# Adding gathered rows by TensorE in two spline stages, and a norm by ln and exp in the third

## The chip, the cores and the metric

One core of one Trainium2 chip runs the kernel. The metric is the device time of one execution in microseconds (us), taken as the median of several runs; one further execution was recorded by the hardware profiler. The engines are TensorE (PE in the profile, PEld for its weight loads), VectorE (DVE), ScalarE (ACT), GpSimd (POOL) and SyncE (SP). The program is written with explicit semaphores: every engine has its own list of instructions, worked off in order, and waits are written by hand.

## The reference

Four graph layers on 100000 nodes and 50000 edges with 32 features, each behind a layer norm and relu, each added to its input. The change lies in the third layer, two spline convolutions with ELU. Cut to what matters:

```python
def spline_conv(x, edge_index, basis, wi, weight, root, bias):
    xW = jnp.einsum('ni,kio->nko', x, weight)
    msg = jnp.zeros((src.shape[0], weight.shape[2]), dtype=x.dtype)
    for s in range(S):                       # S = 8 corners
        msg = msg + basis[:, s, None] * xW[src, wi[:, s]]
    out = jax.ops.segment_sum(msg, dst, num_segments=n)
    out = out / jnp.clip(deg, 1.0)[:, None]
    return out + x @ root + bias
h = jax.nn.elu(spline_conv(h, ..., w1, root1, b1))
h = jax.nn.elu(spline_conv(h, ..., w2, root2, b2))
x = x + h
h = jnp.maximum(_layernorm(x), 0.0)          # (x - m) / sqrt(v + 1e-05)
```

## The kernel before

The kernel works on edges sorted by destination, padded to 392 columns on 128 partitions; a chunk is 8 columns, so each stage has 49 chunks (`g.NCH`). A stage (a `Phase`) makes messages for its edges, sums them by segment in a scan, writes the sums to a table in DRAM, and ends with `seg.mend`, a last DMA from POOL that carries sums over partition seams. The next stage's gathers from that table stand behind that DMA in POOL's list, so stages follow each other strictly. Inside a stage POOL issues, for each chunk, eight indirect DMAs (`gather_from`, L1015), 128 rows of 32 floats each, into one of three ring buffers. The three spline stages are `conv1_edges`, `conv2_edges` (the "second") and `conv3_edges` (the "third"); the change touches the last two and the helper class `Turned`.

`Turned` computes `x @ root` for a chunk of 16 blocks of 32 features (8 for the source side, held in `S`, and 8 for the destination side, loaded into `din`): TensorE transposes into PSUM (`turn`, L2204), ScalarE copies to SBUF (`flatten`, L2211), TensorE multiplies by the root matrix into one of two PSUM banks `psD` (`multiply`, L2221). The ring holds the 16 matching rows of neighbour sums.

Second stage, in order of each engine's list:

- VectorE: `front(c)` waits for the ring and for `tn.done`, adds `psD` and ring into `agg` (L2341) and releases both (`tn.used`, `expo`). `back(c)` forms ELU from `e` and `agg` (L2348 into `S`, L2351 into `yd`) and then the widened `hz` (L1979). The loop runs `back(c)`, `front(c+1)`, then weighs chunk c-1: four products (L1987), four reductions (L1993), a scan (L1916).
- ScalarE: relu and exp (L2315, L2317) of `agg(c+1)`, then `tn.flatten(c+2)`, after the two copies of `hzT` (L2042).
- TensorE: `sp_.turn(c,0)`, product piece 2 of chunk c-1, `sp_.turn(c,1)`, piece 3 of c-1, `tn.turn(c+2)`, pieces 0 and 1 of c, `tn.multiply(c+2)`. A turn is L2019 or L2204, a piece L2032.
- POOL and SP reuse a ring buffer when `tn.used` says that `front` has read it.

Third stage:

- VectorE: `add(c)` (L2507, then `r` = max(agg,0)-1, L2510), `variance(c-1)` (L2514), `centre(c)` (L2518 to L2526: ELU, residual, mean, centred rows), `finish(c-1)` (scaling, the edge message, scan).
- ScalarE: exp of `agg(c)` (L2486), sqrt of the variance of chunk c-1 (L2489), square of the centred rows of c (L2492), `tn.flatten(c+1)` and `et.flatten(c+1)`.
- TensorE: `tn.turn(c)`, `et.turn(c)` (L2379), `tn.multiply(c)`, `et.multiply(c)` (L2392).

`Turned.multiply` already takes a `bias`: it then opens the PSUM bank with a matmul of a row of ones with the bias row, 512 columns wide, and lets the four root matmuls accumulate on it.

Of the kernel before, what the change touches and what calls it, by code (L numbers as in the profile page):

```python
# [12 lines left out]
P = 128  # L13
D = 32
# [2176 lines left out]
class Turned:  # L2191
# [21 lines left out]
    def multiply(self, pe, c, w, bias=None):  # L2213
        g, o = self.g, self.psD[c % 2]
        pe.wait_ge(self.flat, c + 1)
        if c >= 2:
            pe.wait_ge(self.used, c - 1)
        if bias is not None:
            pe.matmul(o[:, :], g.ones[0:1, :], over(bias, 1, 2 * CH), start=True, stop=False, skip_group_check=True)
        for q in range(4):  # L2220
            ins = pe.matmul(o[:, q * P:(q + 1) * P], self.aT[c % 2][:, q * P:(q + 1) * P], w[:, :], start=bias is None,  # L2221
                            stop=bias is None, skip_group_check=bias is not None)
        ins.then_inc(self.done, 1)
# [17 lines left out]
def conv2_edges(g, B, rows_b, W01, S, QB, table, onto):  # L2241

    N2, NR = 2 * CH, 3
    with Phase(g, "c2") as ph:
        lk, expo, below, exped, new = (ph.sem(n) for n in ("lk", "expo", "below", "exped", "new"))
# [4 lines left out]
        agg, e = ph.sb2("agg", [P, N2, D]), ph.sb("e", [P, N2, D])  # L2250
# [6 lines left out]
        @block.gpsimd  # L2257
        def _(pool):
            for c in range(g.NCH):
                if c >= NR:  # L2260
                    pool.wait_ge(tn.used, c - NR + 1)
                gather_from(g, pool, table, QB, ring[c % NR], c, 0, got[c % NR])
            retire(g)
            seg.mend(pool)

        @block.sync
        def _(sp):
            def load(c):
# [63 lines left out]
        def _(v):  # L2332
# [3 lines left out]
            def front(c):  # L2336
                pd = tn.psD[c % 2][:, :].rearrange("p (t f) -> p t f", f=D)
                v.wait_ge(got[c % NR], 16 * CH * (c // NR + 1))
                v.wait_ge(mgot[c % NR], 16 * (c // NR + 1))
                v.wait_ge(tn.done, c + 1)  # L2340
                link(v.tensor_tensor(agg[c % 2][:, :, :], pd, ring[c % NR][:, :, :], ALU.add))  # L2341
                v.sem_inc(tn.used, 1)
                v.sem_inc(expo, 1)

            def back(c):
                cols = slice(c * CH, (c + 1) * CH)
                v.wait_ge(exped, c + 1)
                link(v.scalar_tensor_tensor(S[:, cols, :], e[:, 0:CH, :], -1.0, agg[c % 2][:, 0:CH, :], ALU.add, ALU.max))  # L2348
                if c >= 2:
                    v.wait_ge(kept[c % 2], 16 * (c // 2))  # L2350
                v.scalar_tensor_tensor(yd[c % 2][:, :, :], e[:, CH:N2, :], -1.0, agg[c % 2][:, CH:N2, :], ALU.add, ALU.max).then_inc(new, 1)  # L2351
                sp_.widen(v, c, S[:, cols, :], rows_b[:, cols, 1:4])

            front(0)
            for c in range(g.NCH + 1):
                if c < g.NCH:
                    back(c)
                if c + 1 < g.NCH:
                    front(c + 1)
# [45 lines left out]
def conv3_edges(g, B, rows_b, S, QB, table, onto):  # L2405

    N2, NR = 2 * CH, 3
    with Phase(g, "c3") as ph:
        lk, expo, exped, new = ph.sem("lk"), ph.sem("expo"), ph.sem("exped"), ph.sem("new")
        centred, squared, act_in, act_out, xread = ph.sem("centred"), ph.sem("squared"), ph.sem("ln_in"), ph.sem("ln_out"), ph.sem("xread")  # L2410
        got, dgot, mgot = ([ph.sem(f"{n}{i}") for i in range(NR)] for n in ("got", "dgot", "mgot"))
# [4 lines left out]
        agg, e, r = ph.sb("agg", [P, N2, D]), ph.sb("e", [P, N2, D]), ph.sb("r", [P, N2, D])  # L2416
        x3, xc, sq = ph.sb2("x3", [P, N2, D]), ph.sb2("xc", [P, N2, D]), ph.sb("sq", [P, N2, D])
# [6 lines left out]
        def _(pool):  # L2424
            for c in range(g.NCH):
                if c >= NR:
                    pool.wait_ge(tn.used, c - NR + 1)
# [4 lines left out]
        def _(sp):  # L2432
# [6 lines left out]
            def load_d(c):  # L2439
                if c >= NR:  # L2440
                    sp.wait_ge(tn.turned, c - NR + 1)
                    sp.wait_ge(tn.used, c - NR + 1)
# [24 lines left out]
        def _(pe):  # L2467
            for c in range(g.NCH):
# [3 lines left out]
                tn.multiply(pe, c, g.root[1])  # L2472
                et.multiply(pe, c, 0)
            seg.carry(pe)

        @block.scalar
        def _(act):
# [3 lines left out]

            ahead(0)
            for c in range(g.NCH + 1):
                if c < g.NCH:
                    act.wait_ge(expo, c + 1)
# [13 lines left out]
        def _(v):  # L2499
            link = Link(v, lk)  # L2500

            def add(c):
                cols, pd = slice(c * CH, (c + 1) * CH), tn.psD[c % 2][:, :].rearrange("p (t f) -> p t f", f=D)
                v.wait_ge(got[c % NR], 16 * CH * (c // NR + 1))
                v.wait_ge(mgot[c % NR], 16 * (c // NR + 1))
                v.wait_ge(tn.done, c + 1)
                link(v.tensor_tensor(agg[:, :, :], pd, ring[c % NR][:, :, :], ALU.add))  # L2507
                v.sem_inc(tn.used, 1)
                v.sem_inc(expo, 1)
                link(v.tensor_scalar(r[:, :, :], agg[:, :, :], 0.0, -1.0, ALU.max, ALU.add))  # L2510

# [16 lines left out]
            def finish(c):  # L2528
                cols = slice(c * CH, (c + 1) * CH)
                v.wait_ge(act_out, c + 1)  # L2530
                link(v.reciprocal(rs[:, :], sd[:, :]))
                if c >= 2:
# [5 lines left out]
                                            ALU.max, ALU.mult))  # L2538
                et.message(v, link, c, S, seg, mm)

            for c in range(g.NCH + 1):
                if c < g.NCH:
                    add(c)
# [636 lines left out]
```

## Time and profile before

| what | value |
|---|---|
| median of 3 runs | 5967.79 us (5964.92 to 5974.21) |
| profiled execution, its own time | 5934.39 us |
| span of its instructions | 5932.3 us |
| mean granted TensorE clock | 0.788 of full |
| busy: PE, DVE, ACT, POOL | 39%, 72%, 28%, 74% |
| second spline stage, first gather to the next stage's first | 3242.8 to 3783.3 us |
| third spline stage, the same | 3783.3 to 4309.8 us |

The time of the profiled execution is its span and 2.1 us around it. Busy shares are means over stages with different limits, so the two stages are read by themselves: which engine waits for which, and how long one chunk takes on each. The clock is given as a share of TensorE's full 2.4 GHz; the engine runs at one of two levels, 1.00 or 0.50, and a value between is a mix of the two.

### The profile page before, as it was taken

Reading aid. Unit: us, or ns where it says so; the run is one execution under the profiler, and the core shown is the slowest. Engines: PE = TensorE matmul, PEld = TensorE weight load, DVE = VectorE, ACT = ScalarE, POOL = GpSimd, SP = SyncE. Lnnn points to the kernel's source line nnn. Section 1 sums busy time; section 2 is a strip of 40 time slices with the busy share of each in tenths; the row PEclk is TensorE's granted clock in tenths of the full one; section 3 lists DMA queues with packets and bytes.
Section 4 is the critical chain, followed back from the end, with each engine's and each line's share of the span. In section 5 each row is a group of like instructions: output and inputs, shape, how many; then the busy total and the mean of one; then the engine's idle time right before and its main releaser. Section 6 shows DMA issues by size and latency. Waiting matters only on the chain. (4 is left out here: it accounts for less than half of the span.)

```text
span 5932.3 us, 40170 instructions
## 1 busy us (share of the span) xinstructions
PE 2323.1 (39%) x8143; PEld 1486.2 (25%) x8143; DVE 4272.1 (72%) x8279; ACT 1674.4 (28%) x3087; POOL 4384.8 (74%) x4331
## 2 busy tenths in 40 slices
PE   0000000000655551004666777533367767775231
PEld 0000000000522220003444556433234434433110
DVE  9999997899488869836998788677756756763110
ACT  0000000222422241212332333355545545552000
POOL 7777777777777747777776777577677767775777
PEclk9999999999966675556887888756589889896555
DMA  1111111111377631433443334466545545553110
GB/s 46 29 32 37 28 28 32 24 26 25 84 120 126 110 70 52 129 90 83 108 108 90 57 67 63 69 105 100 96 81 88 87 70 89 85 90 74 48 50 18
DMA packets 641274, 417.06 MB, mean 70 GB/s; under 512 B 358465, under 2 KB 591764, under 8 KB 640263
## 3 DMA queue, kind: packets, MB, share of 16 engines
q0 software_dynamic: 138736, 87.60, 18.1%
q1 hardware_dynamic: 481724, 292.72, 17.0%
q10 hardware_dynamic: 20570, 34.17, 1.6%
q8 instruction: 69, 1.13, 0.1%
q14 instruction: 175, 1.43, 0.1%
HBM read 229.23 MB, written 187.55 MB: 70 GB/s over the span
## 5 line engine op out<-in xcount | busy, mean ns | idle before, releaser
L1015 POOL DMA_INDIRECT gin_ring<-tab,QB x784 | 791.5, 1010 | 242.6 <-issue 238.4
L1015 POOL DMA_INDIRECT c_ring<-tab,QB x784 | 772.0, 985 | 243.4 <-issue 238.4
L2032 PE MATMUL c_psU<-spline,c_hzT 97*128 97x288 f32 x1568 | 551.0, 500 | 234.9 <-DVE c_V L1987 228.2
L1741 POOL DMA_INDIRECT nodes<-H,a_out x392 | 404.5, 1032 | 161.7 <-issue 119.3
L1015 POOL DMA_INDIRECT sort_ring<-xe_tab,b_place x392 | 423.9, 1081 | 122.6 <-issue 119.2
L1015 POOL DMA_INDIRECT sort_ring<-in_x_dram,sort_raw x392 | 416.3, 1062 | 119.8 <-issue 119.2
L2955 POOL DMA_INDIRECT out_dram<-out_rowr,b_out x392 | 387.5, 988 | 142.1 <-issue 119.2
L1015 POOL DMA_INDIRECT c_ring<-a_tab,b_place x392 | 394.1, 1005 | 121.3 <-issue 109.1
L1015 POOL DMA_INDIRECT l_ring<-agg_tab,QA x392 | 393.9, 1005 | 120.6 <-issue 120.6
L1015 POOL DMA_INDIRECT l_ring<-in_x_dram,a_own x376 | 370.6, 986 | 118.7 <-issue 114.3
L2032 PEld LDWEIGHTS c_psU<-spline,c_hzT 97*128 97x128 f32 x1568 | 340.3, 232 | 365.4 <-issue 203.3
L1987 DVE TENSOR_TENSOR c_V<-c_psU,W 128x576 f32<-128x576 f32 x392 | 287.7, 755 | 102.8 <-PE c_psU L2032 68.2
L3024 DVE TENSOR_TENSOR out_rowr<-out_y,out_xin 128x256 f32<-128x256 f32 x49 | 20.9, 426 | 382.4 <-DMA out_dram<-out_rowr,b_out 382.2
L1993 DVE TENSOR_REDUCE c_T<-c_V 128x64 f32<-128x576 f32 x392 | 283.9, 746 | 0.0
L2221 PE MATMUL c_psD<-root,c_aT 128*128 128x128 f32 x784 | 156.1, 362 | 312.3 <-ACT c_aT L2211 312.3
L2221 PEld LDWEIGHTS c_psD<-root,c_aT 128*128 128x128 f32 x784 | 140.6, 263 | 338.7 <-ACT c_aT L2211 333.8
L2042 ACT COPY c_hzT<-c_psT 96x512 f32<-96x512 f32 x196 | 112.3, 582 | 334.8 <-PE c_psT L2019 334.3
L300 DVE TENSOR_TENSOR sort_x<-sort_x 98x512 f32<-98x512 f32 (+1 forms) x315 | 189.4, 601 | 10.8
L301 DVE TENSOR_TENSOR sort_x<-sort_x 98x512 f32<-98x512 f32 (+1 forms) x315 | 189.3, 601 | 10.8
L243 PE MATMUL sort_w_psc<-sort_w_w2c,sort_w_rb1w 64*128 64x32 f32 x2 | 0.6, 409 | 489.9 <-DVE sort_w_rb1w L236 489.9
L444 PE MATMUL sort_jps<-ident,sort_jedge 128*2 128x128 f32 x4 | 1.0, 405 | 482.6 <-DVEq L527 482.6
L2019 PE MATMUL c_psT<-ident,c_hz 128*96 128x128 f32 x784 | 156.0, 351 | 74.2 <-DVE c_hz L1979 73.5
(609 smaller groups left out, 7934.2 us busy)
## 6 DMA issues: line engine op xcount, KB each, us to landing
a_tab<-l_rows SPq DMA_DIRECT2D x49, 468.0 KB, 3.2
tab<-c_rows SPq DMA_DIRECT2D x147, 128.0 KB, 2.0
x_lin<-c_ring SPq DMA_DIRECT2D x49, 256.0 KB, 3.2
c_din<-dst_lin SPq DMA_DIRECT2D x98, 128.0 KB, 2.7
c_ring<-tab SPq DMA_DIRECT2D x98, 128.0 KB, 2.9
c_ring<-tab,QB POOLq DMA_INDIRECT x784, 3.6
dst_lin<-c_yd SPq DMA_DIRECT2D x98, 128.0 KB, 2.9
c_xin<-x_lin SPq DMA_DIRECT2D x98, 128.0 KB, 4.0
```

The costliest lines, as they stand in the source:

```text
L300: link(v.tensor_tensor(lo, x, y, ALU.min))
L301: link(v.tensor_tensor(hi, x, y, ALU.max))
L1015: pool.indirect_dma_start(out=ring[:, at + j, :], out_offset=None, in_=table, in_offset=bass.IndirectOffsetOnAxis(ap=idx[:, w:w + 1], axis ...
L1741: pool.indirect_dma_start(out=g.nodes2, out_offset=bass.IndirectOffsetOnAxis(ap=A.out[:, w:w + 1], axis=0), in_=Z[:, w, :], in_offset=None ...
L1987: v.tensor_tensor(self.V[n % 3][:, :, :, :], self.psU[i % 2][:, :, 0:288].rearrange("p t (o j) -> p t o j", j=9), over(self.W01[:, at:at + ...
L1993: v.tensor_reduce(self.seg.into(c)[:, 2 * i:2 * i + 2, :], self.V[n % 3][:, :, :, :], AX.X, ALU.add).then_inc(self.added, 1)
L2019: ins = pe.transpose(self.psT[n % self.nT][0:3 * D, t * P:(t + 1) * P], self.hz[c % 2][:, 4 * u + t, :, :].rearrange("p k f -> p (k f)"), ...
L2032: ins = pe.matmul(self.psU[i % 2][:, t, 0:288], self.hzT[c % 2][:, (2 * i + t) * P:(2 * i + t + 1) * P], w[:, :, :].rearrange("p o j -> p ...
L2042: act.copy(self.hzT[c % 2][0:3 * D, u * 512:(u + 1) * 512], self.psT[n % self.nT][0:3 * D, :]).then_inc(self.flat, 1)
L2221: ins = pe.matmul(o[:, q * P:(q + 1) * P], self.aT[c % 2][:, q * P:(q + 1) * P], w[:, :], start=bias is None, stop=bias is None, skip_grou ...
L2955: pool.indirect_dma_start(out=out, out_offset=bass.IndirectOffsetOnAxis(ap=B.out[:, w:w + 1], axis=0), in_=rowr[c % NB][:, j, :], in_offse ...
L3024: v.tensor_tensor(rowr[c % NB][:, :, :], y[c % 2][:, :, :], xin[c % NL][:, :, :], ALU.add).then_inc(made, 1)
```

## The change

In the second and third stages `tn.multiply` is called with a row of zeros as bias, so it opens the bank with a 512-column matmul, and a new TensorE step `gather_in` multiplies the ring, 512 columns wide, by the identity and accumulates it into the same bank. `tn.done` now stands behind that step, and POOL and SP wait for `tn.done` in place of `tn.used`. The VectorE adds L2341 and L2507 are gone; ScalarE and VectorE read the sum from `psD`. In the third stage ELU is written as max(psD, min(exp,1)-1), so `r` moves behind the exp, `variance` has no `add` ahead of it, and the norm's factor comes from ScalarE as exp(-0.5 ln(v+eps)) in place of sqrt and a reciprocal on VectorE; a table set that holds both functions is loaded once ahead.

```diff
@@ class Turned
-        ins.then_inc(self.done, 1)
+        if bias is None:
+            ins.then_inc(self.done, 1)
+
+    def gather_in(self, pe, c, ring):
+        rows = ring[:, :, :].rearrange("p t f -> p (t f)")
+        pe.matmul(self.psD[c % 2][:, :], self.g.ident[:, :], rows, start=False, stop=True, skip_group_check=True).then_inc(self.done, 1)
@@ conv2_edges
-                    pool.wait_ge(tn.used, c - NR + 1)
+                    pool.wait_ge(tn.done, c - NR + 1)
...
-                    sp.wait_ge(tn.used, c - NR + 1)
+                    sp.wait_ge(tn.done, c - NR + 1)
...
+            def gathered(c):
+                pe.wait_ge(got[c % NR], 16 * CH * (c // NR + 1))
+                pe.wait_ge(mgot[c % NR], 16 * (c // NR + 1))
+                tn.gather_in(pe, c, ring[c % NR])
             for c in range(2):
                 turn(c)
-                tn.multiply(pe, c, g.root[0])
+                tn.multiply(pe, c, g.root[0], g.zerow[0:1, 0:D])
+            gathered(0)
...
                 sp_.multiply(pe, c, (0, 1), g.spline[1])
+                if c + 1 < g.NCH:
+                    gathered(c + 1)
                 if c + 2 < g.NCH:
-                    tn.multiply(pe, c + 2, g.root[0])
+                    tn.multiply(pe, c + 2, g.root[0], g.zerow[0:1, 0:D])
...
-                act.wait_ge(expo, c + 1)
+                act.wait_ge(tn.done, c + 1)
...
-                act.activation(e[:, :, :], agg[c % 2][:, :, :], ACT.Relu, scale=-1.0).then_inc(below, 1)
+                act.activation(e[:, :, :], tn.psD[c % 2][:, :].rearrange("p (t f) -> p t f", f=D), ACT.Relu, scale=-1.0).then_inc(below, 1)
...
-                link(v.tensor_tensor(agg[c % 2][:, :, :], pd, ring[c % NR][:, :, :], ALU.add))
...
+                v.wait_ge(new, c + 1)
+                v.sem_inc(tn.used, 1)
                 sp_.widen(v, c, S[:, cols, :], rows_b[:, cols, 1:4])
@@ conv3_edges
-                tn.multiply(pe, c, g.root[1])
+                tn.multiply(pe, c, g.root[1], g.zerow[0:1, 0:D])
                 et.multiply(pe, c, 0)
+                pe.wait_ge(got[c % NR], 16 * CH * (c // NR + 1))
+                pe.wait_ge(mgot[c % NR], 16 * (c // NR + 1))
+                tn.gather_in(pe, c, ring[c % NR])
...
+            act.preload_act_table_set("natural_log_exp_and_others")
...
-                    act.activation(e[:, :, :], agg[:, :, :], ACT.Exp).then_inc(exped, 1)
+                    act.wait_ge(tn.done, c + 1)
+                    if c:
+                        act.wait_ge(tn.used, c)
+                    act.activation(e[:, :, :], tn.psD[c % 2][:, :].rearrange("p (t f) -> p t f", f=D), ACT.Exp).then_inc(exped, 1)
                 if c:
                     act.wait_ge(act_in, c)
-                    act.activation(sd[:, :], var[:, :], ACT.Sqrt, bias=g.eps[:, :], scale=1.0 / D).then_inc(act_out, 1)
+                    act.activation(lnv[:, :], var[:, :], ACT.Ln, bias=g.eps[:, :], scale=1.0 / D).then_inc(lns, 1)
+                    act.wait_ge(lns, c)
+                    if c > 1:
+                        act.wait_ge(scaled, c - 1)
+                    act.activation(rs[:, :], lnv[:, :], ACT.Exp, scale=-0.5).then_inc(act_out, 1)
...
-                link(v.scalar_tensor_tensor(agg[:, :, :], e[:, :, :], 1.0, r[:, :, :], ALU.min, ALU.add))
+                link(v.tensor_scalar(r[:, :, :], e[:, :, :], 1.0, -1.0, ALU.min, ALU.add))
+                link(v.tensor_tensor(agg[:, :, :], tn.psD[c % 2][:, :].rearrange("p (t f) -> p t f", f=D), r[:, :, :], ALU.max))
+                v.sem_inc(tn.used, 1)
...
-                link(v.reciprocal(rs[:, :], sd[:, :]))
```

## Rows read from the trace of the kernel before

**Rows 1.** Second stage, waits of POOL and VectorE: total us, times, longest.

```profile
POOL c_ring L1015 <- issue: 119.5, 392, 0.3
...
DVE c_agg L2341 <- DMA c_ring<-tab,QB: 23.4, 4, 10.3
```

**Rows 2.** Third stage, waits of POOL, VectorE and ScalarE, same columns.

```profile
POOL c_ring L1015 <- issue: 119.2, 391, 0.3
...
DVE c_agg L2507 <- DMA c_ring<-tab,QB: 130.5, 46, 18.1
...
ACT c_sq L2492 <- DVE c_xc L2526: 104.2, 49, 3.3
```

**Rows 3.** Groups by line, second then third stage: busy us, mean ns | idle.

```profile
L1015 POOL DMA_INDIRECT c_ring<-tab,QB x394 | 388.7, 987 | 124.5 <-issue 119.5 <-POOLq L99 5.1
...
L2489 ACT ACT_TABLE_LOAD x48 | 61.6, 1283 | 0.8
```

**Rows 4.** Stretches: length; PE, PEld, DVE, ACT, POOL busy (count); clock; DMA share, GB/s.

```profile
3235.00:3785.00 550.00, 402.56 (x1769) 308.68 (x1770) 429.28 (x742) 174.43 (x296) 391.41 (x396) 0.81 0.37 60
3775.00:4320.00 545.00, 197.00 (x740) 161.65 (x740) 363.08 (x792) 264.07 (x392) 396.20 (x403) 0.56 0.60 98
3501.17:3512.71 11.54, 8.95 (x33) 6.68 (x32) 8.85 (x16) 3.56 (x6) 8.79 (x9) 0.70 0.33 58
3512.71:3521.75 9.04, 7.09 (x43) 5.72 (x42) 8.66 (x16) 3.47 (x6) 6.92 (x7) 1.00 0.40 73
```

**Rows 5.** Timeline, second stage, one chunk: start, length (us), engine, line, operation.

```profile
3516.26 1.21 PE L2032 MATMUL c_psU<-spline,c_hzT 97*128 97x288 f32 x4 [1.11 <-DVE c_V L1987]
...
3517.30 0.60 PE L2019 MATMUL c_psT<-ident,c_hz 128*96 128x128 f32 x4
...
3517.74 1.14 PE L2032 MATMUL c_psU<-spline,c_hzT 97*128 97x288 f32 x4
...
3518.43 0.63 ACT L2315 ACTIVATE c_e<-c_agg 128x512 f32<-128x512 f32 x1
...
3519.09 0.63 ACT L2317 ACTIVATE c_e<-c_e 128x512 f32<-128x512 f32 x1
3519.15 2.11 PE L2032 MATMUL c_psU<-spline,c_hzT 97*128 97x288 f32 x8
...
3519.62 0.57 ACT L2211 COPY c_aT<-c_psA 128x512 f32<-128x512 f32 x1
...
3521.09 1.06 PE L2221 MATMUL c_psD<-root,c_aT 128*128 128x128 f32 x8
```

**Rows 6.** Timeline, stage after the third: matmuls of 512 columns (two instructions each).

```profile
4323.90 1.11 PE L2824 MATMUL gin_psA<-ident,gin_agg 128*128 128x128 f32 x4 [13.04 <-DVEq L2906]
...
4326.65 3.65 PE L2626 MATMUL gin_nps<-gin_nxT,center 128*128 128x512 f32 x4
...
4357.79 1.98 PE L2626 MATMUL gin_nps<-gin_nhT,w 128*128 128x512 f32 x4
```

**Rows 7.** Timeline, end of the second stage, VectorE's last `front` and `back`.

```profile
3753.07 0.68 DVE L2341 TENSOR_TENSOR c_agg<-c_psD,c_ring 128x512 f32<-128x512 f32 x1
...
3760.46 0.40 DVE L2348 SCALAR_TENSOR_TENSOR S<-c_e,c_agg 128x256 f32<-128x256 f32 x1
```

**Rows 8.** Timeline, third stage, one chunk and the start of the next.

```profile
4001.67 0.69 DVE L2507 TENSOR_TENSOR c_agg<-c_psD,c_ring 128x512 f32<-128x512 f32 x1 [2.09 <-DMA c_ring<-tab,QB]
...
4002.55 0.63 ACT L2486 ACTIVATE c_e<-c_agg 128x512 f32<-128x512 f32 x1 [0.99 <-DVEq L2509]
4002.61 0.47 DVE L2510 TENSOR_SCALAR c_r<-c_agg 128x512 f32<-128x512 f32 x1 [0.24 <-DVE c_agg L2507]
...
4004.44 0.69 DVE L2522 TENSOR_TENSOR c_x<-c_agg,c_xin 128x512 f32<-128x512 f32 x1
...
4008.09 2.08 PE L2221 MATMUL c_psD<-root,c_aT 128*128 128x128 f32 x8 [6.10 <-ACT c_aT L2211]
...
4010.81 0.64 PE L2204 MATMUL c_psA<-ident,S 128*128 128x128 f32 x2
```

More of the change, by code:

```diff
@@ L2244, in conv2_edges @@
     with Phase(g, "c2") as ph:
-        lk, expo, below, exped, new = (ph.sem(n) for n in ("lk", "expo", "below", "exped", "new"))
+        lk, below, exped, new = (ph.sem(n) for n in ("lk", "below", "exped", "new"))
         got, dgot, mgot = ([ph.sem(f"{n}{i}") for i in range(NR)] for n in ("got", "dgot", "mgot"))
@@ L2249, in conv2_edges @@
         din = [ph.sb(f"din{i}", [P, CH, D]) for i in range(NR)]
-        agg, e = ph.sb2("agg", [P, N2, D]), ph.sb("e", [P, N2, D])
+        e = ph.sb("e", [P, N2, D])
         yd = ph.sb2("yd", [P, CH, D])
@@ L2334, in _ @@
             sp_.fill(v)
[L2336 to L2340, printed above, removed]
-                link(v.tensor_tensor(agg[c % 2][:, :, :], pd, ring[c % NR][:, :, :], ALU.add))
-                v.sem_inc(tn.used, 1)
-                v.sem_inc(expo, 1)
             def back(c):
-                cols = slice(c * CH, (c + 1) * CH)
+                cols, pd = slice(c * CH, (c + 1) * CH), tn.psD[c % 2][:, :].rearrange("p (t f) -> p t f", f=D)
                 v.wait_ge(exped, c + 1)
-                link(v.scalar_tensor_tensor(S[:, cols, :], e[:, 0:CH, :], -1.0, agg[c % 2][:, 0:CH, :], ALU.add, ALU.max))
+                link(v.scalar_tensor_tensor(S[:, cols, :], e[:, 0:CH, :], -1.0, pd[:, 0:CH, :], ALU.add, ALU.max))
                 if c >= 2:
                     v.wait_ge(kept[c % 2], 16 * (c // 2))
-                v.scalar_tensor_tensor(yd[c % 2][:, :, :], e[:, CH:N2, :], -1.0, agg[c % 2][:, CH:N2, :], ALU.add, ALU.max).then_inc(new, 1)
+                v.scalar_tensor_tensor(yd[c % 2][:, :, :], e[:, CH:N2, :], -1.0, pd[:, CH:N2, :], ALU.add, ALU.max).then_inc(new, 1)
+                v.wait_ge(new, c + 1)
+                v.sem_inc(tn.used, 1)
                 sp_.widen(v, c, S[:, cols, :], rows_b[:, cols, 1:4])
-            front(0)
             for c in range(g.NCH + 1):
@@ L2357, in _ @@
                     back(c)
-                if c + 1 < g.NCH:
-                    front(c + 1)
                 if c:
@@ L2408, in conv3_edges @@
     with Phase(g, "c3") as ph:
-        lk, expo, exped, new = ph.sem("lk"), ph.sem("expo"), ph.sem("exped"), ph.sem("new")
+        lk, lns, exped, new = ph.sem("lk"), ph.sem("lns"), ph.sem("exped"), ph.sem("new")
         centred, squared, act_in, act_out, xread = ph.sem("centred"), ph.sem("squared"), ph.sem("ln_in"), ph.sem("ln_out"), ph.sem("xread")
+        scaled = ph.sem("scaled")
         got, dgot, mgot = ([ph.sem(f"{n}{i}") for i in range(NR)] for n in ("got", "dgot", "mgot"))
@@ L2416, in conv3_edges @@
         agg, e, r = ph.sb("agg", [P, N2, D]), ph.sb("e", [P, N2, D]), ph.sb("r", [P, N2, D])
+        lnv = ph.sb("lnv", [P, N2])
         x3, xc, sq = ph.sb2("x3", [P, N2, D]), ph.sb2("xc", [P, N2, D]), ph.sb("sq", [P, N2, D])
@@ L2426, in _ @@
                 if c >= NR:
-                    pool.wait_ge(tn.used, c - NR + 1)
+                    pool.wait_ge(tn.done, c - NR + 1)
                 gather_from(g, pool, table, QB, ring[c % NR], c, 0, got[c % NR])
@@ L2441, in load_d @@
                     sp.wait_ge(tn.turned, c - NR + 1)
-                    sp.wait_ge(tn.used, c - NR + 1)
+                    sp.wait_ge(tn.done, c - NR + 1)
                 sp.dma_start(din[c % NR][:, :, :], lin(g, g.dst_lin, c)).then_inc(dgot[c % NR], 16)
@@ L2484, in _ @@
                 if c < g.NCH:
-                    act.wait_ge(expo, c + 1)
-                    act.activation(e[:, :, :], agg[:, :, :], ACT.Exp).then_inc(exped, 1)
+                    act.wait_ge(tn.done, c + 1)
+                    if c:
+                        act.wait_ge(tn.used, c)
+                    act.activation(e[:, :, :], tn.psD[c % 2][:, :].rearrange("p (t f) -> p t f", f=D), ACT.Exp).then_inc(exped, 1)
                 if c:
                     act.wait_ge(act_in, c)
-                    act.activation(sd[:, :], var[:, :], ACT.Sqrt, bias=g.eps[:, :], scale=1.0 / D).then_inc(act_out, 1)
+                    act.activation(lnv[:, :], var[:, :], ACT.Ln, bias=g.eps[:, :], scale=1.0 / D).then_inc(lns, 1)
[3 more added lines that the diff above has]
+                    act.activation(rs[:, :], lnv[:, :], ACT.Exp, scale=-0.5).then_inc(act_out, 1)
                 if c < g.NCH:
@@ L2500, in _ @@
             link = Link(v, lk)
[L2502 to L2510, printed above, removed]
             def variance(c):
@@ L2538, in finish @@
                                             ALU.max, ALU.mult))
+                v.sem_inc(scaled, 1)
                 et.message(v, link, c, S, seg, mm)
             for c in range(g.NCH + 1):
-                if c < g.NCH:
-                    add(c)
                 if c:
```

## The prediction, made before the changed kernel ran

> **What bounds the kernel now.** I first read the waits by engine inside each of the two stages, because the page's busy shares mix stages. In both, POOL waits for nothing but its own issue [rows 1, 2], so the indirect gathers run from the first to the last without a pause. One gather costs 0.987 us busy and 119.5/392 = 0.305 us of issue [rows 1, 3], 1.292 us together, and eight make a chunk: 10.33 us. That is the pace of both stages: 49 chunks, about 506 of each stage's 527 to 540 us. The second view is VectorE's waits. In the third stage its add waits for the gather in 46 of 49 chunks, 130.5 us in all [rows 2]: VectorE has some 2.7 us of slack per chunk there. In the second it waits only 4 times [rows 1]: the loop through VectorE and TensorE runs at nearly the same pace as the gathers. The third view, the stretches, shows why that is a balance of two halves: a chunk at full clock takes 9.04 us, the one before it with clock 0.70 takes 11.54 [rows 4], and their mean is 10.29. So removing VectorE work can buy nothing in the steady part of either stage. What can change the time is a loop that grows past 10.33 us per chunk, and the tails after the last gather.
>
> **The change, part by part.**
>
> The new matmuls. A 512-column matmul is two instructions. Four instructions take 1.98 us at the full level and 3.65 at the low one [rows 6], so one such matmul is 0.99 or 1.83 us. Each chunk gets two, the zero-row one and `gather_in`.
>
> Second stage. `gather_in(c+1)` stands on TensorE between pieces 0, 1 and `tn.multiply(c+2)`. Its wait for the ring holds back `tn.multiply(c+2)`, the turns of chunk c+1 and pieces 2 and 3 of chunk c, for which VectorE's products wait. More important, `tn.multiply(c+2)` needs `tn.flatten(c+2)`, which stands on ScalarE behind relu and exp of c+1, and these now wait for `gather_in(c+1)`. Before, they hung on VectorE's add and ran beside the pieces. So a ring of waits closes on TensorE alone. From the start of `gather_in` at full clock: 0.99 for itself, 0.05 to ScalarE, 0.66 for relu and 0.53 for exp (3518.43 to 3519.09 to 3519.62), 0.57 copy, 0.05 back [rows 5]: 2.85, of which TensorE stands idle 1.86. Then the zero row 0.99, the root matmuls 0.90 (1.06 less the 0.16 by which a successor starts early, as the turn of 0.60 is followed after 0.44), three turns of 0.44, pieces of 1.04, 0.97 and 1.94 for two [rows 5]: 5.27. The sum is 2.85 + 0.99 + 0.90 + 5.27 = 10.01 us, 0.3 below the gather pace. VectorE, with 8.66 busy less the add of 0.68 [rows 4, 7] and a new wait of about 0.1 ahead of `hz`, isn't late in it. The cover is thin: a low-clock stretch adds half its length where TensorE is busy. The nearest rows give the two ends: no low stretch (10.01, hidden), or the mix of before, where the chunk at 0.70 is low for 11.54 x 0.30/0.50 = 6.9 us and every second chunk is like it [rows 4]: 3.46 us lost in two chunks, 1.73 per chunk, 11.7 us. The clock fell before in chunks with several gaps of TensorE; the new order has one gap of 1.86 and is otherwise packed, so I sit near the lower end: a quarter of that, 10.44 us. The lag is then 48 x 0.11 = 5 us, with ends 0 and 48 x 1.37 = 66.
>
> The second stage's tail. After the last gather VectorE ran its last add, then all of chunk 46's weighing, and only 7.39 us later `back(48)` [rows 7]. Now `back(48)` stands right behind chunk 46's weighing, done earlier, and starts 0.99 + 0.05 + 0.66 + 0.63 + 0.06 = 2.39 us after `gather_in(48)`. That saves 5.0, and up to 2 more since the add stood behind `hz`. I take 6. Second stage: -1 us (ends -7 and +60).
>
> Third stage. Here the ring is longer: `gather_in(c)`, exp(c), `centre(c)`, square(c), `tn.flatten(c+1)`, `tn.multiply(c+1)`, `et.multiply(c+1)`, `gather_in(c+1)`. Before, it ran from the add at 4001.67 to the root matmuls at 4008.09 and their end near 4010.2, 8.5 us [rows 8], well under 10.33. Now: `gather_in` 0.99 or 1.83; to exp 0.05 and exp 0.63; 0.10 to VectorE; `r`, now behind the exp, 0.50 (its 0.47 and a step); the max from PSUM and the release, 0.90 (the add to `r` took 0.94); from the residual add at 4004.44 to TensorE's start at 4008.09, 3.65 [rows 8]. That is 5.83 off TensorE. Then zero row 0.99 or 1.83, and root and edge matmuls 2.72 at the low level (4008.09 to 4010.81) [rows 8], half that, 1.36, at full. All at full: 5.83 + 3.34 = 9.17, hidden. All at low: 5.83 + 6.38 = 12.21. Which of them? This stage is granted 0.56 [rows 4], its root matmuls take 2.08 us where the second stage's take 1.06 [rows 5, 8], and they follow 6.10 us of idleness. The new ring still leaves TensorE idle for about 5 us per chunk, so a burst begins at the low level; the nearest row, a burst after 13.04 us of idleness, was still at it 2.75 to 6.4 us in [rows 6]. Later in the burst it should rise, as the second stage does reach full with TensorE busy for 7.09 of 9.04 us [rows 4]. I take three quarters of the burst at low: 4.79 + 0.84 = 5.62, and 11.45 us per chunk. Against 10.33 that is 48 x 1.12 = +54 us (ends 0 and +90).
>
> What is hidden in the third stage: VectorE loses the add of 0.69 and the reciprocal, and has slack. The table loads, 48 of 1.283 us for sqrt [rows 3] and as many for exp, lie in ScalarE's idle time: the square still waits 104.2 us for VectorE [rows 2], and exp 0.99 us for the add with its load done [rows 8]. With the loads gone those waits grow by as much, and what is late next is the same VectorE work. If that cover were absent they would be worth 96 x 1.28 = 123 us. Ln and the second exp, on 16 columns, stand behind exp(c) while ScalarE waits for `centre`. The tail grows by about 1 us, as `gather_in` and the later `r` replace the add. The Trainium skill (ScalarE: Activation LUTs, Table sets: the hidden batching unit) tells one to batch by table set and budgets 2.7 us for a switch, so by it the sum would be lower by some 96 x 2.7 = 259 us, an estimate from that page; the waits show ScalarE off the path.
>
> Releases of ring buffers move from VectorE's add to `gather_in`; three buffers let TensorE lag almost two chunks before POOL or SP stall, but a lag at the last chunk lengthens the stage all the same.
>
> **The sum.** -1 + 54 + 1 = +54 us. The profiled execution's 5934.4 (span 5932.3 and 2.1 around it) becomes 5988; the runs' median of 5967.8 stands 33 above it, and the same 54 gives 6022 us.
>
> **Rivals.**
> (1) More work lifts the clock and both rings hide. TensorE in the second stage, busy 402.56 of 550 us, is granted 0.81; in the third, busy 197 of 545, 0.56 [rows 4], so level goes with work. Then the rings take 10.01 and 9.17 us, the gathers pace both stages, and only tails are left: about -6 + 0, 5962 us, not slower. It decides where the third stage's idleness of 5 us no longer brings the low level; the 6.10 us gap that ended at low speaks against it. The Trainium skill (TensorE: Matmul & The Clock Gate, Part 1) says that the throttled state is the default and activity releases it, which by itself favours this rival; rows 4 agree in direction.
> (2) Both rings bind: the second stage keeps its old mix of levels, 11.7 us per chunk and +60 net, and the third +55: 6083 us. For it speaks that 10.01 leaves only 0.3 us of cover; against it that gaps in TensorE become fewer.
> (3) The table loads lie on the path after all: -123, 5845 us. Against it, exp started 0.88 us after the add's start [rows 8], about what the add of 0.69 and its release take.
> That the loads stay in spite of the change would cost nothing, as they are hidden now.
>
> **How the numbers follow.** Forecast (second stage hidden or nearly, third bound by its ring, 5990 to 6058): 0.60. Rival 1: 0.14. Rival 2: 0.18. Rival 3: 0.03; the rest is unnamed. About 0.2% (12 us) is what a measurement of this kernel can tell from no change. Rival 1 lies within it, rival 3 and part of the rest are faster: faster 0.07, same 0.15, slower 0.78. The range takes rival 1 and nearly all of rival 2: 5960 to 6085.
>
> **What would show it.** Right: in the third stage TensorE's zero-row matmul waits for ScalarE's copy, and POOL waits for `tn.done`; chunk starts are 11 to 12 us apart; the clock there is still mixed. In the second stage chunks near 10.3 and an earlier end by some 5 us after the last gather. Table loads vanish and ScalarE's waits grow. Wrong: POOL without waits in the third stage and chunks at 10.3 (rival 1), or second-stage chunks over 11 us (rival 2).

## The result, and the profile after

The changed kernel took 6083.04 us (median of 4 runs, 6066.34 to 6094.87) against 5966.35 us of the kernel before beside it: ratio 1.0191, 95% interval 1.0176 to 1.0205. It is 117 us slower; the forecast was 6022 us, the upper edge of the range 6085.

Where the time is, the first gathers of the stages tell. Timeline of POOL, kernel before: last gather of the second stage, then the first gathers of the third stage and of the one behind it (start, length).

```profile
3747.81 0.94 POOL L1015 DMA_INDIRECT c_ring<-tab,QB  x1 [0.30 <-issue]
...
3783.30 0.99 POOL L1015 DMA_INDIRECT c_ring<-tab,QB  x1 [2.48 <-POOLq L99]
...
4309.79 0.99 POOL L1015 DMA_INDIRECT gin_ring<-tab,QB  x1 [2.47 <-POOLq L99]
```

Timeline of the changed kernel: the same of POOL, with the first gather of the second stage ahead; and TensorE's first and last `gather_in` of the two stages.

```profile
3257.88 0.99 POOL L1015 DMA_INDIRECT c_ring<-tab,QB  x1 [2.57 <-POOLq L99]
...
3269.66 1.90 PE L2228 MATMUL c_psD<-c_ring,ident 128*128 128x512 f32 x2 [0.67 <-DMA c_ring<-tab,QB]
...
3786.07 0.94 POOL L1015 DMA_INDIRECT c_ring<-tab,QB  x1 [0.31 <-issue]
...
3815.45 1.02 PE L2228 MATMUL c_psD<-c_ring,ident 128*128 128x512 f32 x2
...
3841.72 0.99 POOL L1015 DMA_INDIRECT c_ring<-tab,QB  x1 [2.57 <-POOLq L99]
...
3854.49 2.07 PE L2228 MATMUL c_psD<-c_ring,ident 128*128 128x512 f32 x2 [4.60 <-DMA c_ring<-tab,QB]
...
4429.91 1.27 PE L2228 MATMUL c_psD<-c_ring,ident 128*128 128x512 f32 x2
...
4449.24 0.99 POOL L1015 DMA_INDIRECT gin_ring<-tab,QB  x1 [2.63 <-POOLq L99]
```

The second stage went from 540.5 to 583.8 us (+43.3), the third from 526.5 to 607.5 (+81.0). A chunk now takes (3815.45 - 3269.66)/48 = 11.37 us in the second stage and (4429.91 - 3854.49)/48 = 11.99 in the third; the gathers alone would give 10.33. The profiled executions differ by 145.5 us (6079.85 against 5934.39): 124 in the two stages, 21 in stages whose code is unchanged, which vary from execution to execution (over the profiled executions of all kernels below the second stage's first gather came between 3242.8 and 3267.2 us). The medians differ by 117.

Waits of the changed kernel, second stage and then third (total us, times, longest); they answer to [rows 1] and [rows 2].

```profile
POOL c_ring L1015 <- issue: 121.8, 393, 2.0
PE c_psD L2219 <- ACT c_aT L2211: 87.4, 50, 1.8
POOL c_ring L1015 <- PE c_psD L2228: 31.6, 12, 3.3
...
DVE c_r L2523 <- ACT c_e L2497: 257.1, 49, 21.7
PE c_psD L2219 <- ACT c_aT L2211: 239.1, 48, 5.5
ACT c_sq L2507 <- DVE c_xc L2533: 170.8, 49, 3.8
POOL c_ring L1015 <- issue: 107.7, 348, 1.5
POOL c_ring L1015 <- PE c_psD L2228: 60.5, 34, 2.2
```

POOL, which before waited for nothing but its issue, now waits for `gather_in` (L2228) to free ring buffers. In nearly every chunk of both stages TensorE's zero row (L2219) waits for ScalarE's copy: the ring is closed. VectorE, with less to do, just waits longer.

Stretches of the changed kernel, one chunk each from `gather_in` to `gather_in`: three of the second stage, two of the third (columns as in [rows 4]).

```profile
3550.57:3560.66 10.09, 8.27 (x41) 5.68 (x40) 8.19 (x15) 3.41 (x6) 7.65 (x9) 1.00 0.67 66
3570.76:3584.14 13.38, 11.56 (x41) 7.79 (x40) 8.19 (x15) 3.41 (x6) 8.74 (x10) 0.74 0.39 54
...
3610.91:3622.61 11.70, 9.88 (x41) 7.12 (x40) 8.18 (x15) 3.41 (x6) 7.97 (x8) 0.85 0.40 54
...
4106.17:4118.50 12.33, 7.71 (x21) 4.46 (x19) 6.33 (x14) 2.93 (x7) 8.04 (x9) 0.64 0.59 92
4191.17:4202.54 11.37, 6.23 (x21) 3.77 (x19) 6.34 (x14) 2.93 (x7) 7.81 (x9) 0.80 0.58 92
```

In the second stage a chunk takes 10.09 us at the full clock and 13.38 with one spell at the low one. Through the stage runs of five to seven chunks of the first kind alternate with two or three of the second, with one of 11.70 behind them. In the third stage chunks of 12.33 alternate with chunks of 11.3 to 12.1.

Where the clock falls, the timeline of TensorE shows: the zero row of a second-stage chunk at full clock, then a chunk of 13.38.

```profile
3553.41 1.12 PE L2219 MATMUL c_psD<-zeros,ones 1*128 1x512 f32 x2 [1.82 <-ACT c_aT L2211]
...
3570.76 1.02 PE L2228 MATMUL c_psD<-c_ring,ident 128*128 128x512 f32 x2
3573.60 2.05 PE L2219 MATMUL c_psD<-zeros,ones 1*128 1x512 f32 x2 [1.82 <-ACT c_aT L2211]
3575.58 2.07 PE L2221 MATMUL c_psD<-root,c_aT 128*128 128x128 f32 x8
3577.45 1.06 PE L2019 MATMUL c_psT<-ident,c_hz 128*96 128x128 f32 x4
3578.30 2.13 PE L2032 MATMUL c_psU<-spline,c_hzT 97*128 97x288 f32 x4
3580.22 0.73 PE L2019 MATMUL c_psT<-ident,c_hz 128*96 128x128 f32 x4
3580.79 1.14 PE L2032 MATMUL c_psU<-spline,c_hzT 97*128 97x288 f32 x4
```

`gather_in` runs at full, TensorE stands idle 1.82 us behind relu, exp and the copy, and what follows, zero row, root, first turn and first pieces, runs at half speed until about 3580.2. Behind the same idle time of 1.82 the chunk at 3550.57 stayed at full; which of the two comes, the rows don't say. In the third stage the burst runs at half speed from the zero row on, or nearly so. In 25 of the 49 chunks, as in the one shown, it does so to its end, `gather_in` at 1.9 us or more; in 22 the clock has risen by then and `gather_in` takes 1.17 to 1.31. Timeline of TensorE and ScalarE (it answers to [rows 8]):

```profile
4103.45 2.08 PE L2221 MATMUL c_psD<-root,c_aT 128*128 128x128 f32 x8
...
4105.32 1.06 PE L2395 MATMUL c_psE<-we,c_eT 104*128 104x256 f32 x2
...
4106.17 1.92 PE L2228 MATMUL c_psD<-c_ring,ident 128*128 128x512 f32 x2
...
4108.12 0.60 ACT L2497 ACTIVATE c_e<-c_psD 128x512 f32<-128x512 f32 x1 [4.50 <-PE c_psD L2228]
...
4113.16 0.57 ACT L2211 COPY c_aT<-c_psA 128x512 f32<-128x512 f32 x1
...
4113.78 2.07 PE L2219 MATMUL c_psD<-zeros,ones 1*128 1x512 f32 x2 [4.62 <-ACT c_aT L2211]
```

### The profile page after: what moved, and what is told of

The parts are those of the page before. It is cut to its first block and busy times, and to the rows that moved or that the text cites. A ratio compares the mean times of both kernels' runs of the same rounds, so it can differ in the third digit from the quotient of the medians.

```text
span 6078.1 us, 40756 instructions
## 1 busy us (share of the span) xinstructions
PE 2547.8 (42%) x8535; PEld 1553.6 (26%) x8535; DVE 4202.4 (69%) x8132; ACT 1551.3 (26%) x3042; POOL 4397.0 (72%) x4331
## 5 line engine op out<-in xcount | busy, mean ns | idle before, releaser
L2032 PE MATMUL c_psU<-spline,c_hzT 97*128 97x288 f32 x1568 | 516.3, 475 | 168.1 <-DVE c_V L1987 160.5
L2032 PEld LDWEIGHTS c_psU<-spline,c_hzT 97*128 97x128 f32 x1568 | 324.2, 220 | 282.4 <-issue 185.6
L2219 PE MATMUL c_psD<-zeros,ones 1*128 1x512 f32 x196 | 165.6, 937 | 326.5 <-ACT c_aT L2211 326.5
L2523 DVE TENSOR_SCALAR c_r<-c_e 128x512 f32<-128x512 f32 x49 | 20.9, 427 | 257.1 <-ACT c_e L2497 257.1
```

What stands on the lines that cost most here:

```text
L2032: ins = pe.matmul(self.psU[i % 2][:, t, 0:288], self.hzT[c % 2][:, (2 * i + t) * P:(2 * i + t + 1) * P], w[:, :, :].rearrange("p o j -> p ...
L2523: link(v.tensor_scalar(r[:, :, :], e[:, :, :], 1.0, -1.0, ALU.min, ALU.add))
```

## The experiments

My theory: in each stage the longer of two things sets the chunk, the gathers or the ring through TensorE's zero row and `gather_in`; how long the ring is hangs on how much of TensorE's part runs at the low clock. Rivals: the added matmuls cost their time whatever the clock; the norm's new operations cost something; the order of the lists, not the added work, makes the ring.

The stage lengths below run from first gather to first gather in each profiled execution; the ratio is to the kernel before on the same chip.

| kernel | ratio [95%] | second stage | third stage |
|---|---|---|---|
| before | 1 | 540.5 | 526.5 |
| changed | 1.0191 [1.0176, 1.0205] | 583.8 | 607.5 |
| e1 second stage only | 1.0079 [1.0062, 1.0096] | 577.9 | 531.0 |
| e2 third stage only | 1.0132 [1.0115, 1.0150] | 540.6 | 610.0 |
| e3 norm only | 0.9995 [0.9985, 1.0006] | 541.5 | 536.3 |
| e4 no zero row | 0.9986 [0.9976, 0.9996] | 532.9 | 535.1 |
| e5 `gather_in` earlier in the second | 1.0110 [1.0093, 1.0127] | 530.5 | 612.0 |
| e6 third stage reordered | 1.0099 [1.0082, 1.0116] | 592.0 | 545.8 |
| e8 third stage filled | 1.0103 [1.0086, 1.0119] | 588.3 | 541.5 |
| e9 second stage filled | 1.0113 [1.0096, 1.0130] | 526.4 | 610.5 |
| e7 e4, e5 and e6 together | 1.0010 [1.0001, 1.0019] | 529.4 | 543.4 |
| e10 second only, e4 and e5 | 0.9978 [0.9969, 0.9987] | 527.4 | 526.4 |
| e11 second only, e4 | 0.9989 [0.9980, 0.9998] | 533.1 | 527.4 |

Stages of the same code scatter: 577.9 to 592.0 us for the second as changed, 607.5 to 612.0 for the third as changed, 526.4 to 531.0 for the third as before. Differences of a few us between stages of two executions tell little by themselves.

**One stage at a time (e1, e2).** From the changed kernel, `conv3_edges` (e1) or `conv2_edges` (e2) goes back to the form before.

```diff
@@ e1, conv3_edges
-                tn.multiply(pe, c, g.root[1], g.zerow[0:1, 0:D])
+                tn.multiply(pe, c, g.root[1])
...
-                tn.gather_in(pe, c, ring[c % NR])
...
+                link(v.tensor_tensor(agg[:, :, :], pd, ring[c % NR][:, :, :], ALU.add))
@@ e2, conv2_edges
-                    gathered(c + 1)
...
-                    tn.multiply(pe, c + 2, g.root[0], g.zerow[0:1, 0:D])
+                    tn.multiply(pe, c + 2, g.root[0])
...
+                link(v.tensor_tensor(agg[c % 2][:, :, :], pd, ring[c % NR][:, :, :], ALU.add))
```

> The second stage as changed, the third as before. Theory (each stage is held by its own ring of waits through TensorE): the second stage, gather to gather, 584 us against 540 before, so about +43 us: 6009 us. Rival (the second stage only looks longer because of the third, or the profiled execution was an odd one): 5966 us, no change.

> The third stage as changed, the second as before. Theory: the third stage 607 us against 527, about +80 us: 6046 us; the two stages' losses add up to the whole. Rival (the loss of the second stage carries over into the third, as less time between transfers): 5990 us or less.

Measured: +0.79% (6006.35 against 5962.84 us, +44) and +1.32% (6043.18, +80). The two add up to 124 us where both together made 117: the stages lose independently, each about what its own stretch shows.

**The norm alone (e3).** The kernel before, with ln and exp for sqrt and reciprocal.

```diff
+            act.preload_act_table_set("natural_log_exp_and_others")
...
-                    act.activation(sd[:, :], var[:, :], ACT.Sqrt, bias=g.eps[:, :], scale=1.0 / D).then_inc(act_out, 1)
+                    act.activation(lnv[:, :], var[:, :], ACT.Ln, bias=g.eps[:, :], scale=1.0 / D).then_inc(lns, 1)
+                    act.wait_ge(lns, c)
...
+                    act.activation(rs[:, :], lnv[:, :], ACT.Exp, scale=-0.5).then_inc(act_out, 1)
...
-                link(v.reciprocal(rs[:, :], sd[:, :]))
```

> The kernel before with the third stage's norm alone changed to ln and exp, the table set loaded once ahead; the adds stay on VectorE. Theory (the table loads lay in ScalarE's idle time): 48 loads of sqrt's set and as many of exp's vanish, the time stays within 0.2%, 5966 us. Rival 1 (they lay on the path): 5845 us. Rival 2 (ln and the second exp, ahead of the square on ScalarE, are what made the third stage longer): above 6000 us.

Measured: 5959.02 us, no difference. The ScalarE groups of its third stage show one table load where there were 95 (48 for sqrt, 47 for exp); its waits show the time that came free as a wait. Before, exp's wait stood at:

```profile
ACT c_e L2486 <- DVEq L2509: 73.1, 46, 9.6
```

In e3:

```profile
L2483 ACT ACT_TABLE_LOAD x1 | 1.3, 1283 | 5.4 <-PEq L99 5.4
```

```profile
ACT c_e L2488 <- DVEq L2515: 145.8, 49, 10.2
...
ACT c_sq L2498 <- DVE c_xc L2532: 125.2, 49, 3.3
```

Exp's wait doubled, and the square's wait for VectorE grew from 104.2 us [rows 2] to 125.2: 94 us in all. The loads were hidden. The 536.3 us in the table are from a profiled execution 18 us above the median of its runs: its gathers took 1000 ns in the mean against 983, 7 us, and its tail behind the last gather was 3 us longer.

**Without the zero row (e4).** The first root matmul opens the bank; nothing else changes.

```diff
-        if bias is not None:
-            pe.matmul(o[:, :], g.ones[0:1, :], over(bias, 1, 2 * CH), start=True, stop=False, skip_group_check=True)
...
-            ins = pe.matmul(o[:, q * P:(q + 1) * P], self.aT[c % 2][:, q * P:(q + 1) * P], w[:, :], start=bias is None,
+            ins = pe.matmul(o[:, q * P:(q + 1) * P], self.aT[c % 2][:, q * P:(q + 1) * P], w[:, :], start=q == 0 or bias is None,
```

> The changed kernel without the zero-row matmul: the first root matmul opens the PSUM bank, the other three and gather_in accumulate. Theory (a ring of waits, of which the zero row is 1.0 us at the full and 2.0 us at the low clock): the second stage's ring goes from 10.09 to 9.1 us at full clock, the third's from 12.3 to 10.3 at the low one, both near or under the gather pace of 10.3: 5960 to 5995 us. Rival (the work that TensorE does in all is what counts, half of the added work is gone): half of the loss, 6025 us.

Measured: 5957.56 us, ratio 0.9986. Without one instruction pair per chunk and stage the whole loss is gone, as a sum: in the profiled execution the second stage is 7.6 us shorter than before the change, the third 8.6 longer. At the low clock it is 2.07 us of a third-stage ring of 12.33; without it the ring falls to the gathers' pace and POOL waits for its issue alone (third stage, waits):

```profile
POOL c_ring L1015 <- issue: 119.2, 391, 0.3
```

The 8.6 us left there are longer gathers (mean 995 ns against 983, 4.7 us) and a tail 4.0 us longer. The clock did not rise there (0.65 against 0.66 in the third stage), so it was length, not level, that this edit took away. In the second stage the chunk at full clock was 9.98 us, only 0.11 shorter where I expected 1.0: behind the root matmuls the first turn now waits for VectorE's `hz`, 19.5 us in 32 chunks, which the zero row had covered. Chunks with a fall came down much further, from 13.38 to about 10.7, and POOL waits for its issue alone there too.

**Another order in the second stage (e5).**

```diff
+                if c + 1 < g.NCH:
+                    gathered(c + 1)
                 if c + 2 < g.NCH:
                     turn(c + 2)
                 sp_.multiply(pe, c, (0, 1), g.spline[1])
-                if c + 1 < g.NCH:
-                    gathered(c + 1)
```

> The changed kernel, with one step moved in TensorE's list of the second stage: gather_in(c+1) ahead of the turn of c+2 and of pieces 0 and 1 of chunk c, about 2.5 us earlier at full clock; all the work stays. Theory (the ring: relu, exp and the copy behind gather_in leave TensorE idle for 1.82 us in every chunk, and now run beside the pieces): the second stage falls from 584 to 540 us or a little less, 6038 us. Rival (TensorE's added work in itself is too much for the stage): 6083 us as before the move.

Measured: second stage 530.5 us, ratio 1.0110. The turns and pieces now stand in the gap behind `gather_in`, TensorE's clock over the stage is 0.95, and `gather_in` waits for the gathers:

```profile
PE c_psD L2228 <- DMA c_ring<-tab,QB: 75.4, 43, 3.0
```

All of the second stage's loss, and 10 us more, is undone with the same work.

**The third stage reordered (e6).**

```diff
+            turns(0)
             for c in range(g.NCH):
                 tn.multiply(pe, c, g.root[1], g.zerow[0:1, 0:D])
-                et.multiply(pe, c, 0)
+                if c + 1 < g.NCH:
+                    turns(c + 1)
...
                 tn.gather_in(pe, c, ring[c % NR])
+                et.multiply(pe, c, 0)
...
+                if c + 1 < g.NCH:
+                    ahead(c + 1)
                 if c < g.NCH:
                     act.wait_ge(tn.done, c + 1)
```

> The changed kernel, with the third stage's lists reordered and all the work kept: TensorE turns chunk c+1 ahead of gather_in(c), the edge matmul follows gather_in, and ScalarE copies the turned chunk c+1 ahead of exp(c). Theory (a ring of 12 us through gather_in, exp, centre, square, copy, zero row, root): it opens, the gathers pace the stage again at any clock, it falls from 607 to about 530 us, 6005 us. Rival (TensorE's work at the low clock, some 8 us per chunk, is what the stage waits for): 6060 us or more.

Measured: third stage 545.8 us against 607.5, at a clock of 0.53, lower than ever. ScalarE's copy no longer stands behind exp and the square, so the ring is open, and the low level costs nothing more. But 545.8 is 19 us above the kernel before, though POOL waits for its issue alone. The gathers themselves became longer: their groups in the third stage, before and in e6 (busy us, mean ns | idle):

```profile
L1015 POOL DMA_INDIRECT c_ring<-tab,QB x392 | 385.2, 983 | 121.7 <-issue 119.2 <-POOLq L99 2.5
```

```profile
L1015 POOL DMA_INDIRECT c_ring<-tab,QB x391 | 401.7, 1027 | 121.3 <-issue 118.8 <-POOLq L99 2.5
```

0.044 x 391 = 17 us, nearly all of the rest.

**The idle time filled (e8, e9).** More work for TensorE, outside the ring's products: seven matmuls of 432 columns per chunk ahead of the zero row in the third stage (e8), or two behind `gather_in` in the second (e9).

```diff
@@ e8, conv3_edges
+                for _ in range(7):
+                    pe.matmul(psZ[:, 0:432], g.ident[:, :], B.run[:, 0:3, :, :].rearrange("p c f w -> p (c f w)"), start=True, stop=True)
                 tn.multiply(pe, c, g.root[1], g.zerow[0:1, 0:D])
@@ e9, conv2_edges
                     gathered(c + 1)
+                    pe.wait_ge(sp_.flat, 2 * c + 2)
+                    for _ in range(2):
+                        pe.matmul(sp_.psT[0][:, 0:432], g.ident[:, :], B.run[:, 0:3, :, :].rearrange("p c f w -> p (c f w)"), start=True, stop=True)
```

> The changed kernel with more work: in the third stage seven matmuls of 432 columns into a PSUM bank that nobody reads stand in TensorE's list between the turn of a chunk and its zero row, where it sat idle for about 5 us per chunk. At full clock they take about 5.1 us and fit. Theory (the ring is long because TensorE falls to the low level in that idle time): the clock stays at full, the ring takes about 9.1 us, the stage falls from 607 to about 530 us, 6005 us. Rival (the clock follows something else, or work is what counts): the added work lengthens the ring, 6083 us up to 6300 us.

> The changed kernel with more work: in the second stage two matmuls of 432 columns, whose result nobody reads, stand between gather_in(c+1) and the zero row of c+2, where TensorE sat idle for 1.82 us per chunk; at full clock they take about 1.45 us. Theory (chunks of 13.4 us come from falls to the low level after that idle time): none are left but the first few, all take 10.1 us, the stage falls from 584 to about 540 us, 6040 us. Rival (the falls have another cause, or the work counts): 6083 us or more.

Measured: third stage 541.5 us in e8, second 526.4 in e9; each added work and was faster by 66 and 57 us in its stage, and in each POOL waits for its issue alone. Both missed my 530 and 540 by more than 10 us, as the gathers took 1017 ns in the mean in e8 and 962 in e9. Stretch of e8's third stage, then two rows of its timeline; stretch of e9's second stage, with the wait ahead of its zero row.

```profile
3843.00:4392.00 549.00, 472.22 (x1620) 249.84 (x1620) 314.73 (x689) 146.03 (x346) 406.06 (x400) 0.95 0.69 96
```

```profile
4115.29 1.12 PE L2219 MATMUL c_psD<-zeros,ones 1*128 1x512 f32 x2
4116.34 1.16 PE L2221 MATMUL c_psD<-root,c_aT 128*128 128x128 f32 x8
```

```profile
3249.00:3795.00 546.00, 495.71 (x2178) 325.46 (x2178) 406.18 (x695) 171.91 (x300) 393.76 (x409) 0.95 0.43 63
```

```profile
PE c_psD L2219 <- ACT c_aT L2211: 18.8, 49, 0.7
```

The added matmuls do not cost their time whatever the clock: with the zero row and everything else in place, the level alone makes a ring that binds or one that does not. In the third stage the clock went from 0.66 to 0.95, zero row and root from 2.07 and 2.08 us to 1.12 and 1.16. In e9 chunks of 13.38 are gone behind the first one; nearly all take 10.09.

**All three edits (e7), and the second stage alone (e10, e11).** e7 puts the edits of e4, e5 and e6 together. e10 takes those of e4 and e5 and keeps the third stage of before; e11 takes that of e4 alone, again with the third stage of before.

```diff
@@ e10, conv2_edges
+                if c + 1 < g.NCH:
+                    gathered(c + 1)
                 if c + 2 < g.NCH:
                     turn(c + 2)
                 sp_.multiply(pe, c, (0, 1), g.spline[1])
...
+            ins = pe.matmul(o[:, q * P:(q + 1) * P], self.aT[c % 2][:, q * P:(q + 1) * P], w[:, :], start=q == 0 or bias is None,
@@ e10, conv3_edges
                 tn.multiply(pe, c, g.root[1])
```

> Three edits on the changed kernel together: the second stage's gather_in ahead of the next turns and pieces, the third stage's turns ahead of gather_in with the slope's product behind it, and no zero row. My theory (each stage is set by the longer of the gather's 10.3 us and a second ring whose length TensorE's clock sets): the second stage keeps the 530 us of the earlier gather_in, since the gather sets it already; the third falls under the 546 us of the reordering alone, to 527 to 537 us, with no wait left between the zero row and the flatten copy. Ratio to the kernel before 0.996 to 1.002. Rival (the clock falls further as TensorE gets less to do, and the third stage stays at 545 us or over): ratio 1.002 to 1.005.

> The second stage alone changed, with gather_in ahead of the next turns and pieces and no zero row; the third stage as in the kernel before. My theory: the gather's 10.3 us sets the chunk of the second stage, and with the add gone from VectorE its tail and its start are a little shorter: 526 to 532 us against 540; the third stage is the old one, 526 to 531 us. Ratio 0.997 to 0.9995. Rival (the gain of the second stage is lost at the start of the third, whose first chunks wait): ratio 0.9995 to 1.001.

> The second stage alone changed, without the zero row and in the order of the changed kernel; the third stage as in the kernel before. My theory: the second ring is 9.98 us at the full clock, under the gather's 10.3, and 10.7 us in the stretches at a lower clock, as the run without the zero row showed: second stage 531 to 535 us, third 526 to 531. Ratio 0.998 to 1.000; against the same kernel with the earlier gather_in no more than 3 us apart. Rival (the order matters as much as the zero row): this one is 4 us or more slower than the one with the earlier gather_in.

Measured: e7 5945.57 us against 5938.27, e11 5930.50, e10 5925.13. e10 beats both kernels, by 13 us or 0.22% (interval 0.13 to 0.31%) the kernel before. Its gain is in the second stage (527.4 against 540.5) and 8 of those 13 us lie in the tail: 27.4 us from the last gather to the next stage's first against 35.5. The other 5 are the gathers, 974 ns in the mean against 987.

```profile
3746.09 0.94 POOL L1015 DMA_INDIRECT c_ring<-tab,QB  x1 [0.30 <-issue]
...
3773.45 0.99 POOL L1015 DMA_INDIRECT c_ring<-tab,QB  x1 [2.48 <-POOLq L99]
```

Against e11 the earlier `gather_in` is worth 5 us, more than the 3 that I had expected, and past the 4 that were my rival's mark: the order does count beside the zero row. Not in the steady part, where POOL waits for its issue alone in e11 too and its chunks of 10.7 us are covered: 4.3 us lie in the tail, 31.7 us in e11. In e7 my expectation for the third stage was 6 to 16 us too short: no ring binds, but the gathers stay long (mean 1022 ns, 0.039 x 391 = 15 us over before).

## Why the prediction was right and wrong

**The mechanism held, the share of the low clock did not.** The gathers' pace as the bar, the ring of waits in either stage, TensorE's wait for ScalarE's copy and POOL's for `tn.done` are what the trace shows. The ring's lengths held too: 10.01 us predicted for the second stage at full clock, 10.09 measured, with an idle gap of 1.86 predicted and 1.82 measured; 12.21 predicted for the third stage all at low, 12.33 measured.

**The step that failed is the share of the low clock, in both stages.** Second stage: I argued that the new order, having one gap and being otherwise packed, would keep "a quarter" of the old mix of levels, 10.44 us per chunk. Measured is 11.37, that is (11.37 - 10.09)/1.73 = 0.74 of that mix. The one gap is enough: where the clock falls, it falls right behind it, and with the gap filled (e9) it no longer does. A full fall came in 16 of 48 chunks and a shorter one in 5; a quarter of the old mix would be one in eight. And a fall costs more than before, 13.38 - 10.09 = 3.29 us in place of 11.54 - 9.04 = 2.50 [rows 4]. The spell itself is about as long as before, 13.38 x 0.26/0.50 = 7.0 us against 6.9, but what it slows, zero row and root first, now stands in the ring; `gather_in` ran at full there (1.02). The cover of 0.3 us which I named as thin was no cover. The term was +5 and came to 48 x 1.04 = 50.

Third stage: I took "three quarters of the burst at low", 11.45 us. Measured is 11.99, (11.99 - 9.17)/(12.21 - 9.17) = 0.93 of the burst. That it would rise later in the burst was inferred from the second stage, where TensorE is busy most of the time; in the third a burst of some 6 us follows an idle gap of 4.6 to 5.5. It did rise in about every second chunk, but no sooner than about `gather_in`, the last step; in the others, as in the chunk shown, even that is at 1.92. The term was +54 and came to 48 x 1.66 = 80. Together the two lags came to 130 us in place of 59.

**The second stage's tail** was forecast 6 us shorter. In the changed kernel it can't be seen, as TensorE lags at the last gather (3841.72 - 3786.07 = 55.7 us). Where the ring no longer binds and the order is that of the changed kernel, it is 1.8 us shorter (e4), 3.8 (e11) or 4.4 (e9); with `gather_in` earlier, an order that I had not priced, 7.6 (e5, 27.9 us) or 8.1 (e10). So the direction was right and 6 was somewhat much, and the lag, ten times the +5 that I had set against it, covered it.

**The table loads** were forecast hidden, and e3 shows it. By the budget of the Trainium skill (ScalarE: Activation LUTs, Table sets: the hidden batching unit) they would have been worth 259 us, an estimate; the measured ratio is 0.9995, and the measurement decides.

**The rivals.** Rival 2 (both rings bind, 6083 us) is what happened, with its sign, second-stage chunks over 11 us. Its +60 and +55 for the two stages were the wrong way round: +43 and +81 measured. That their sum meets the measured median of 6083.04 is luck. It had 0.18; I weighed it down with the argument that fewer gaps mean fewer falls, the same argument that failed above. Rival 1 (more work lifts the clock and both rings hide) failed in its outcome, but its rule holds: the second stage's clock did rise, from 0.82 to 0.87 over its stretch and the third's from 0.56 to 0.66, and e8 and e9 show that with still more work the rings do hide. The Trainium skill (TensorE: Matmul & The Clock Gate, Part 1) has activity release the throttle; these runs agree in direction (0.66 to 0.95 in e8). What counts for the time is not the stage's mean clock, however, but the level of the instructions in the ring: e6 was faster than the changed kernel at 0.53.

## What to carry to other kernels

A step moved from an engine with slack to another is priced by the ring of waits that it closes, not by busy time: add up one turn of that ring at both clock levels, and if the bar lies between the two sums, don't count on the full level where the ring holds an idle gap, even a short one. Here 1.82 us of idleness per chunk came with a low spell in 21 of 48 chunks, and 4.6 to 5.5 us with one in every chunk. Before a matmul is added, see whether one that exists can do its work (here the first root matmul could open the bank), and put other work of TensorE into the gap behind the step that others wait for. What frees an engine that is not the bound buys little in the steady part; here, once the ring was short enough, it bought 4 to 8 us in a tail, and some 5 us by gathers that VectorE held up less.

## What the runs showed that I had not expected

- A matmul from a single row of weights (1x512) costs as much as one from 128: the zero row took 1.12 us at full and 2.05 to 2.07 at low, `gather_in` 1.02 to 1.13 and 1.90 to 2.08. Its little arithmetic was no discount, and it stood where the ring was tightest.
- Added idle-time work made a stage 57 to 66 us faster (e8, e9).
- The bar itself moves, as the gathers' own length follows what VectorE does beside them: mean 983 ns in the third stage before, 1027 in e6. A chunk of gathers took 10.1 us in e9's second stage and 10.7 in e6's third. Timeline of POOL and VectorE in e6:

```profile
4106.80 0.94 POOL L1015 DMA_INDIRECT c_ring<-tab,QB  x1 [0.30 <-issue]
4106.84 0.42 DVE L2545 SCALAR_TENSOR_TENSOR c_yd<-c_xc,c_rs 128x256 f32<-128x256 f32 x1
...
4114.38 0.69 DVE L2533 TENSOR_TENSOR c_x<-c_agg,c_xin 128x512 f32<-128x512 f32 x1 [0.22 <-DVE c_agg L2528]
4114.55 1.33 POOL L1015 DMA_INDIRECT c_ring<-tab,QB  x1 [0.30 <-issue]
...
4116.14 0.69 DVE L2537 TENSOR_TENSOR c_xc<-c_x,c_s 128x512 f32<-128x512 f32 x1
4116.19 1.46 POOL L1015 DMA_INDIRECT c_ring<-tab,QB  x1 [0.30 <-issue]
4116.75 0.42 DVE L2545 SCALAR_TENSOR_TENSOR c_yd<-c_xc,c_rs 128x256 f32<-128x256 f32 x1
```

The long gathers (1.33, 1.46) began just after a VectorE operation on two SBUF inputs had begun; the one of 0.94 began just before such an operation. The Trainium skill (SBUF — State Buffer, Who interferes with whom) says that such an instruction contends with a GpSimd instruction that reads SBUF; the rows fit that. Over e6's third stage, gathers that began while VectorE was idle took 0.94 us in the mean (169 of them), beside L2533 or L2537 of that kernel, both inputs in SBUF, 1.29 (73), and beside L2401 or L2528, with one input in PSUM, 0.94 (62). The change itself moved one input away: ELU's operation into `S` read two SBUF buffers before (L2348), and 36 gathers of the second stage that began beside it took 1.13 us; in the changed kernel it reads `psD` in PSUM (L2352), and 14 such gathers took 0.95. No run changed that alone, so how much of each stage's difference it makes is not shown.
